# The second batch normalised by tiles of 128 tokens and turned by TensorE inside the first loop units; third batch's chunks, piece maxima and a ScalarE copy moved

## The edit

Batch 1 is no longer loaded by chunks. Its tokens are loaded at the start, tokens on the partitions, into `xt` and `moments` (both free until the third batch), and no moments of it go through DRAM. A tile of 128 tokens has five steps: `tile_norm` (VectorE, tensor_scalar of 128x512 float32 in place, two pointer scalars), `tile_high` (ScalarE copy to float16), `tile_low` (GpSimd subtraction, 128x512), `tile_turn` (TensorE, 8 transposes), `tile_copy` (ScalarE for even, VectorE for odd tiles, 128x1024 float16 from PSUM). The parts lie in a ring of 4 places that are free at that time. Tiles 0 and 1 are made before the loop (beside `values_in` t = 3 and t = 5), tile 0 is turned and tile 2 made right ahead of it, the others are made in units 2, 4, 6, 8 and 10 and turned in units 1 (tile 1), 4, 6, 8, 10, 12 and 14. `queries(1)` goes from unit 7 to 15, its DMAs from units 8 and 16 to 16 and 20. The third batch's stages, statistics and loads are moved; for b above 2 only chunk 2's `chunk_high` and `remainder` go from units 23, 24 to 24, 25. Three `piece_top` steps leave the units u = 1 of n = 3, 7, 11, and three are added in u = 2 of n = 4, 5, 9. The filling of `pt` and of the ones in `v` comes earlier.

```diff
-TOPS_AT, TOPS_SKIP, SPLITS_AT, SCALE_LATER = (1, 4, 7), ((1, 1), (2, 1)), (5, 7), 5
+TOPS_AT, TOPS_SKIP, SPLITS_AT, SCALE_LATER = (1, 4, 7), ((1, 1), (2, 1), (3, 1), (7, 1), (11, 1)), (5, 7), 5
+TOPS_TOO = ((4, 2), (5, 2), (9, 2))
...
-CHUNKS_AT = ((8, 11, 11, 12), (10, 11, 12, 14), (18, 22, 23, 24), (22, 25, 26, 27))
+CHUNKS_AT = ((8, 11, 11, 12), (10, 11, 12, 14), (18, 22, 24, 25), (22, 25, 26, 27))
 STAGES = ("center", "scale", "chunk_high", "remainder")
-THIRD_MOMENTS_AT, THIRD_LOADS_AT, THIRD_STAGES_AT = (2, 6), (2, 4), (0, 3, 4, 5)
-
-THIRD_STATS_AT, THIRD_LATER, THIRD_CHUNKS_AT = (6, 7, 11, 12), 10, (19, 21, 27, 29)
-
-SECOND_AT = {-2: (("center", 0), ("scale", 0), ("center", 1), ("center", 3)),
-             -1: (("chunk_high", 0), ("scale", 1), ("remainder", 0), ("center", 2)),
-             0: (("chunk_high", 1), ("scale", 2), ("remainder", 1), ("scale", 3)), 1: (("chunk_high", 2), ("remainder", 2)),
-             2: (("chunk_high", 3),), 3: (("remainder", 3), ("fill_ones", None))}
+
+THIRD_STATS_AT, THIRD_MOMENTS_AT, THIRD_LOADS_AT = (6, 7, 9, 10), (11, 13), (2, 5, 23, 25)
+THIRD_CHUNKS_AT = ((18, 20, 21, 22), (20, 22, 23, 24), (26, 28, 29, 30), (28, 30, 31, 32))
+
+RING = 4
+SECOND_TILES_AT = {3: 2, 4: 4, 5: 6, 6: 8, 7: 10}
+SECOND_TURNS_AT = {1: 1, 2: 4, 3: 6, 4: 8, 5: 10, 6: 12, 7: 14}
+SECOND_QUERIES_AT, SECOND_QUERIES_LOW_AT, SECOND_STACK_AT = 15, 16, (16, 20)
...
-            moments = [THIRD_LATER + unit for unit in THIRD_MOMENTS_AT]
-            chunks = [tuple(first + after for after in THIRD_STAGES_AT) for first in THIRD_CHUNKS_AT]
-            loads = THIRD_LOADS_AT + tuple(chunks[e][3] + 1 for e in range(EC - 2))
...
+    def make_tile(t):
+        add("tile_norm", t)
+        add("tile_high", t)
+        add("tile_low", t)
+
+    def turn_tile(t):
+        add("tile_turn", t)
+        add("tile_copy", t)
...
+        if t in (3, 5):
+            make_tile(t // 2 - 1)
         if t == TT - 1:
             add("max_rows", 0)
-        second_batch(t - TT)
+            add("fill_ones", 1)
     add("values_low", 0, TT - 1)
+    turn_tile(0)
+    make_tile(2)
...
-                if (g, u) == (0, 7):
+                if unit_index(n, u) == SECOND_QUERIES_AT or b and (g, u) == (0, 7):
                     add("queries", b + 1)
...
-            if n == 0:
-                second_batch(u)
+            second_tiles(unit_index(n, u))
...
-            if tops and u in TOPS_AT and (n, u) not in TOPS_SKIP:
+            if tops and (u in TOPS_AT and (n, u) not in TOPS_SKIP or (n, u) in TOPS_TOO):
...
+        xs_second = [place[:, :].rearrange("p (k e) -> p k e", k=TT // 2) for place in (xt, moments)]
+        ring = [piece_parts[:, 0], piece_parts[:, 1], parts[:, :, :],
+                turned[:, :, :, :].rearrange("p l e q -> p l (e q)")]
...
             def load_chunk(b, e):
 
-                if b > 1:
+                if chunk_index(b, e) < 2:
+                    sp.wait_ge(tile_low, 2 * (e + 1))
+                else:
                     sp.wait_ge(xn_done, chunk_index(b, e) - 1)
...
-                load_chunk(1, 0)
-                load_chunk(1, 1)
                 sp.dma_start(p32[:, 1, :, 0:OWN], a["mask_t"]).then_inc(mask_loaded, 16)
                 sp.dma_start(piece[:, :], a["mask_q"]).then_inc(mask_loaded, 16)
+                for pair in range(TT // 2):
+                    load_tokens(1, pair)
...
-                if b > 1:
+                if b > 2:
                     sp.wait_ge(scaled, chunk_index(b, 0))
+                else:
+                    sp.wait_ge(tile_low, TT)
...
+            def tile_turn(t):
+
+                use = USE["tile_turn", t]
+                take(use)
+                pe.wait_ge(tile_low, t + 1)
+                turn_parts(use, lambda l, e: ring[t % RING][:, l, e * P:(e + 1) * P])
...
+            def tile_high_(t):
+                act.wait_ge(tile_normed, t + 1)
+                if t >= RING:
+                    filled(USE["tile_turn", t - RING])
+                nc.scalar.activation(ring[t % RING][:, 0], tokens_of(t), ACT.Copy).then_inc(tile_high, 1)
+
+            def tile_copy(t):
+                if t % 2:
+                    return
+                filled(USE["tile_turn", t])
+                nc.scalar.activation(xn_v[:, 1, :, :, t * P:(t + 1) * P], turned_tile("tile_turn", t), ACT.Copy
+                                     ).then_inc(tile_copied[0], 1)
...
             def fill_probabilities():
 
-                pool.wait_ge(stats_done, 2 * TT)
+                for s in range(2):
+                    pool.wait_ge(first_low[s], TT // 2)
...
+            def tile_low_(t):
+                pool.wait_ge(tile_high, t + 1)
+                nc.gpsimd.tensor_tensor(ring[t % RING][:, 1], tokens_of(t), ring[t % RING][:, 0], ALU.subtract
+                                        ).then_inc(tile_low, 1)
...
+            def tile_norm(t):
+                dve.wait_ge(moments_done, 3 + t // (TT // 2))
+                nc.vector.tensor_scalar(tokens_of(t), tokens_of(t), tile_moments[:, 0, t:t + 1], tile_moments[:, 1, t:t + 1],
+                                        ALU.subtract, ALU.mult).then_inc(tile_normed, 1)
```

More of the change, by code:

```diff
@@ L126, in normalisation @@
             put(start + unit, "token_stats", b, pair)
-        if third:
-            moments = [THIRD_LATER + unit for unit in THIRD_MOMENTS_AT]
-            chunks = [tuple(first + after for after in THIRD_STAGES_AT) for first in THIRD_CHUNKS_AT]
-            loads = THIRD_LOADS_AT + tuple(chunks[e][3] + 1 for e in range(EC - 2))
-        else:
-            moments, chunks, loads = (MOMENTS_OUT_AT, MOMENTS_IN_AT), CHUNKS_AT, LOADS_AT
+        moments, loads, chunks = (THIRD_MOMENTS_AT, THIRD_LOADS_AT, THIRD_CHUNKS_AT) if third else \
+            ((MOMENTS_OUT_AT, MOMENTS_IN_AT), LOADS_AT, CHUNKS_AT)
         put(start + moments[0], "token_moments", b)
@@ L152, in keys, with second_tiles @@
             add("keys", n, half, part)
-    def second_batch(at):
-        for stage, e in SECOND_AT.get(at, ()):
-            add(stage, *(1, e)[:1 if e is None else 2])
+    def make_tile(t):
[5 more added lines that the diff above has]
+        add("tile_copy", t)
+    def second_tiles(unit):
+        for t, at in SECOND_TURNS_AT.items():
+            if at == unit:
+                turn_tile(t)
+        for t, at in SECOND_TILES_AT.items():
+            if at == unit:
+                make_tile(t)
     def first_split(first, last):
@@ L308, in timeline @@
                 add("values_low", b + 1, 2 * g + u // 6)
-            if (g, u) == (1, 0) and b + 1 < B:
+            if b + 1 < B and (unit_index(n, u) == SECOND_QUERIES_LOW_AT or b and (g, u) == (1, 0)):
                 add("queries_low", b + 1)
-            if (g, u) in STACK_QUERIES_AT and b + 1 < B:
-                add("queries_stack", b + 1, STACK_QUERIES_AT.index((g, u)))
+            for part in range(2):
+                if b + 1 < B and (unit_index(n, u) == SECOND_STACK_AT[part] or b and (g, u) == STACK_QUERIES_AT[part]):
+                    add("queries_stack", b + 1, part)
             for stage, at in TAIL.items():
@@ L1128, in output_c @@
                 last.then_inc(work_ready, 1)
-            run({"keep_busy": keep_busy, "weight_turn": weight_turn, "piece_turn": piece_turn, "first_turn": first_turn, "queries": queries, "keys": keys, "values_in": values_in, "max_chunk": max_chunk,
+            run({"keep_busy": keep_busy, "weight_turn": weight_turn, "piece_turn": piece_turn, "first_turn": first_turn, "tile_turn": tile_turn, "queries": queries, "keys": keys, "values_in": values_in, "max_chunk": max_chunk,
                  "max_rows": max_rows, "scores": scores, "values": values, "heads_turn": heads_turn,
@@ L1180, in chunk_high @@
                 act.wait_ge(scaled, k + 1)
-                if b >= 2 and e == 0:
+                if e == 0:
                     act.wait_ge(work_ready, USE["keys", (b - 1) * NG - 1, 1] + 1)
@@ L1335, in _ @@
             run({"masks": masks, "first_center": first_center, "first_high": first_high_, "first_copy": first_copy,
-                 "weight_high": weight_high, "keys_high": keys_high, "first_queries_stack": first_queries_stack, "chunk_high": chunk_high, "queries": queries, "keys": keys,
+                 "tile_high": tile_high_, "tile_copy": tile_copy, "weight_high": weight_high, "keys_high": keys_high, "first_queries_stack": first_queries_stack, "chunk_high": chunk_high, "queries": queries, "keys": keys,
                  "values_in": values_in, "max_rows": max_rows, "scores": scores, "keys_low_stack": keys_low_stack, "heads_copy": heads_copy,
```

146 lines of the change are left out of this document (66 added, 80 removed).

## The computation

```python
x = x + attention(layernorm(x))      # qkv projection, causal softmax, out projection
y = layernorm(x)                     # scan over the 8 batches, state c of 512 for each of 1024 tokens:
# f, i = sigmoid(y@wf.T + c@uf.T + bf), sigmoid(y@wi.T + c@ui.T + bi); g = tanh(y@wc.T + c@uc.T + bc); c = f*c + i*g
x = x + tanh(y @ wo.T + c_final @ uo.T + bo)
```

## Where the time went without the edit

| | |
|---|---|
| median of 3 runs | 797.5 us (795.5 to 799.06) |
| the profiled execution | 796.23 us, span of the slowest core (2) 794.0 us |
| the other cores' spans | 786.1 to 792.8 us |
| mean granted TensorE clock, core 2 | 0.982 |
| TensorE (PE) matmul busy | 730.3 us, 92% of the span |
| VectorE (DVE) / ScalarE (ACT) / GpSimd (POOL) busy | 532.2 / 462.8 / 390.4 us |
| the chain that ended last, by engine | PE 68%, DVE 10%, ACT 7%, issue 4%, DMA 4% |

### One profiled run, no edit

How to read it: one execution, slowest core, us unless ns; L and a number is a source line. 1 busy time by engine, 2 the same in 40 slices (tenths; PEclk the granted TensorE clock), 3 DMA queues, 4 the chain that set the end, 5 groups by cost and what they waited for, 6 DMA issues and landing times.

```text
span 794.0 us, 21283 instructions; the slowest of 8 cores (786.1 to 794.0 us)
## 1 busy us (share of the span) xinstructions
PE 730.3 (92%) x8327; PEld 464.0 (58%) x8327; DVE 532.2 (67%) x1241; ACT 462.8 (58%) x947; POOL 390.4 (49%) x379
## 2 busy tenths in 40 slices
PE   7997698879999989999999999999999899999992
PEld 3453454445555545555555555565555479999991
DVE  5889867757886887688687768665564318543445
ACT  3735466546766666588677667866765734422223
POOL 6147446747764774677487557733333434000003
PEclk9999899989999999999999999999999999999996
DMA  8755456764656467666957656535874330300002
GB/s 253 251 121 166 118 152 208 209 200 114 179 182 195 127 191 182 188 183 187 263 139 216 175 169 182 135 112 157 255 221 105 113 116 16 134 2 3 2 2 106
DMA packets 74659, 119.73 MB, mean 151 GB/s; under 512 B 26176, under 2 KB 37440, under 8 KB 72512
## 3 DMA queue, kind: packets, MB, share of 16 engines
q1 hardware_dynamic: 67072, 110.10, 47.2%
q10 hardware_dynamic: 7488, 8.27, 4.1%
HBM read 75.28 MB, written 14.74 MB: 113 GB/s over the span
## 4 chain that ended last, share of the span: by engine, by line
PE 68%; DVE 10%; ACT 7%; issue 4%; DMA 4%; POOL 2%; ACTq 2%; SPq 2%; POOLq 1%; DVEq 0%
PE ps L871 51%; PE ps L1037 6%; PE ps L1017 4%; PE ps L988 3%; PE ps L982 2%; ACTq L1256 1%; SPq L733 1%; DVE kstage L1596 1%; DVE xt L1577 1%; ACT xn L1184 1%; PE ps L882 1%; DMA v<-in_w_att 1%; ACT qs L1221 1%; DVE unmaxed L1627 1%; DMA moments_dram<-token_moments 1%
## 5 line engine op out<-in xcount | busy, mean ns | idle before, releaser
L1439 POOL TENSOR_TENSOR pt<-p,pt 128x512 f16<-128x512 f32 (+7 forms) x256 | 207.2, 816 | 223.1 <-ACT p L1238 217.3
L871 PE MATMUL ps<-xn,w_in 128*128 128x512 f16 (+1 forms) x1152 | 208.6, 326 | 2.7 <-DVE v L1601 2.3
L871 PE MATMUL ps<-w_in,xn 128*128 128x512 f16 x768 | 187.7, 383 | 4.4 <-POOL xn L1432 4.4
L1235 ACT ACTIVATE pt<-ps,exp_scale 128x512 f16<-128x512 f32 (+7 forms) x256 | 128.1, 501 | 49.9 <-PE ps L1019 44.5
L1238 ACT ACTIVATE p<-ps,exp_scale 128x512 f32<-128x512 f32 (+7 forms) x256 | 129.0, 504 | 10.0 <-POOL pt L1439 10.0
L871 PEld LDWEIGHTS ps<-xn,w_in 128*128 128x128 f16 x1152 | 88.4, 98 | 78.6 <-issue 12.4
L1037 PEld LDWEIGHTS ps<-v,pt 128*128 128x128 f16 x2048 | 94.1, 98 | 52.0 <-POOL pt L1439 4.6
L1627 DVE CUSTOM_DVE_ANT_0 unmaxed<-ps,mask_q,mx_from 128x512 bf16<-128x512 f32 x128 | 93.8, 748 | 42.2 <-PE ps L988 40.9
L871 PEld LDWEIGHTS ps<-w_in,xn 128*128 128x128 f16 x768 | 73.1, 98 | 80.8 <-POOL xn L1432 4.7
L1037 PE MATMUL ps<-v,pt 128*128 128x65 f16 x2048 | 104.7, 193 | 4.0 <-POOL pt L1439 2.3
L1017 PE MATMUL ps<-qs,ks 128*128 128x128 f16 (+7 forms) x1024 | 78.0, 195 | 10.2 <-ACT qs L1221 8.7
(11 more groups left out here) (149 smaller groups left out, 950.6 us busy)
## 6 DMA issues: line engine op xcount, KB each, us to landing
ks<-kstage SPq DMA_DIRECT2D x264, 64.0 KB, 2.3
piece<-in_w_ff SPq DMA_DIRECT2D x64, 256.0 KB, 4.6
xt<-in_x_t SPq DMA_DIRECT2D x26, 512.0 KB, 5.0
xs<-in_x_nat SPq DMA_DIRECT2D x24, 512.0 KB, 5.8
ff_dram<-piece_parts SPq DMA_DIRECT2D x32, 256.0 KB, 3.7
ks<-kstage ACTq DMA_DIRECT2D x120, 64.0 KB, 2.3
moments<-moments_dram SPq DMA_DIRECT2D x7, 1024.0 KB, 6.1
pt<-in_x_nat SPq DMA_DIRECT2D x8, 512.0 KB, 10.3
```

What stands on the lines that cost most here:

```text
L871: last = nc.tensor.matmul(out, lhs(x, e), rhs(y, e), start=start and e == 0 and k == 0, stop=stop and e == EC - 1 and k == len(PASSES) - 1 ...
L1235: nc.scalar.activation(pt_v[:, u, 0, :, u * OWN:NQ], bank, ACT.Exp, scale=exp_scale[:, 0:1])
L1439: nc.gpsimd.tensor_tensor(pt_v[:, u, 1, :, u * OWN:NQ], p32[:, count % 2, :, 0:NQ - u * OWN], pt_v[:, u, 0, :, u * OWN:NQ], ALU.subtract). ...
```

## On the chip

Run time went down by 1.7%.

The changed kernel takes 783.9 us, the one before 797.4 beside it: a ratio of 0.983, 95% interval 0.981 to 0.986, so about 1.7% less. The forecast of 781 is 2.9 us too low and the range holds the result. But some of the forecast's terms are wrong by more than that, and partly cancel.

The account below looks back on a forecast made before the run. TensorE fills 92% of the span, but VectorE's batch 1 chunk passes bound 66.8 to 95 us; 796.2 - 11.9 + 5.2 + 1.7 - 7.6 - 2.5 - 1.2 = 779.9, plus 1.3 for the median: 781.2 us, range 773 to 791.

Parts of the forecast that it names:

- groups n = 0 and 1: First two loop groups: n = 0 gains 11.9 us as batch 1's chunk work leaves, n = 1 loses 5.2.
- the 1.8 us of turns: Group n = 0: three added turns of eight transposes on TensorE, 3 x 0.6 us.
- the 0.5 of friction: Group n = 0: 0.5 us added because all five engines are fuller than in n = 1.
- TensorE is the bound there, so all of it counts: Group n = 1: four turns (2.4 us) and `queries(1)` (2.8) add in full, 16.3 to 21.5 us.
- the steps ahead of the loop: Ahead of the loop: two VectorE norms (2 x 0.54) and the turn of tile 0 (0.6) cost 1.7 us.
- the norm and GpSimd: Ahead of the loop: VectorE's second norm issues before GpSimd's `weight_low` 3, costing nothing more; bound 3.8 us if GpSimd is first.
- the third batch's term: Group n = 4: earlier load and remainder remove the unit 36 wait and low clock, gain 7.6 us, bounds 0 and 10.
- Rival 4: Loop turns: the tile chain stalls TensorE at each of seven turns, slower at 804.5 us; chance 0.07.
- Rival 2: Third batch: dense GpSimd pushes the fourth remainder past unit 36, the 7.6 us are not won, 789 us; chance 0.11.
- the prediction's own signs of being wrong: Loop: n = 1 to 3 outgrow turns and queries, TensorE waits over 2 us, or copy waits not shrinking some 2.5 us.
- chunk 2: Batches 3 to 7: `chunk_high` leaving unit 23 stops delaying the `max_rows` copy, gain 2.5 us, between 0 and 3.4.
- the piece maxima: Groups n = 7 and 11: VectorE is spared a 0.67 us pass ahead of max steps, gain 1.2 us.

Follow-up runs that it names:

- Experiment 9: Only the second batch's part of the change kept, third batch, chunk 2 and piece maxima as before the change: 787.2 us, ratio 0.991 to the kernel before.
- experiment 8: The changed kernel with the second norm placed behind GpSimd's `weight_low` 3 instead of ahead of it: 784.9 and 787.1 us, ratio 0.987.
- Experiment 4: The changed kernel with the third batch's four chunk stages and last two loads back in their units of before: 782.4 us, ratio 0.983.
- experiment 7: The changed kernel with chunk 2 of batches 3 to 7 back in units 23 and 24: 787.5 and 788.7 us in two runs.
- experiment 6: The changed kernel with all piece maxima back in their units of before: 781.3 us in one run.

## Review

### Why the prediction was right, and where not

**Right in its mechanism: groups n = 0 and 1.** The excess of n = 0 was VectorE's chunk work, and it went: −14.5 against −11.9. Neither the 1.8 us of turns nor the 0.5 of friction show; 16.7 us is near the lower end of the bounds given (16.3, turns hidden in waits). In n = 1 it is +7.6 against +5.2. On core 4 four waits between 86 and 105 us (0.91 for the `max_rows` copy, 0.57 for a max step, 1.01 for a copy out of the values' bank, 0.50 for the last turned tile, ahead of `queries(1)`) make 3.0 us there; "TensorE is the bound there, so all of it counts" was a lower end, not a value. The friction that the prediction put into n = 0 was in n = 1. The sum of both, −6.9, was forecast at −6.7; that it came so near is two misses of 2.5 us that cancel. Experiment 9, with this part alone, gives 8.0 us by the runs; the prediction's terms for it make 5.0. The difference is mostly the next point.

**Too dear: the steps ahead of the loop.** +1.7 forecast, −0.2 measured. The stretch from 40 to 66.8 us has TensorE busy for 26.77 us as before, but the turn of tile 0 stands behind `max_rows`, at 66.91, so it counts in n = 0; and the two norms do not push the max steps.

**Right: the norm and GpSimd.** The guess that VectorE is first held (0.16 us ahead), and experiment 8 shows the price of the other order, 2.9 us of start, against a bound of 3.8; by the ratios it is some 3 us of time, which the intervals do not separate from none. In the loop the norms cost little. Their eight durations (min, median, max in ns):

```profile
L1552 DVE TENSOR_SCALAR xt<-xt,tile_moments x4: 541/544/1470, 56.6 to 75.1; 128x512 f32<-128x512 f32 x4
L1552 DVE TENSOR_SCALAR moments<-moments,tile_moments x4: 534/540/765, 79.2 to 94.9; 128x512 f32<-128x512 f32 x4
```

One has 1470, one 765. Rival 4, a stalled tile chain, did not happen: no turn waits for `tile_low`.

**Wrong: the third batch's term**, −7.6 for n = 4. Experiment 4 gives the worth of the new places with the rest of the change in place: −4.2 in n = 4, +1.6 in n = 2, +2.6 in n = 3, nothing measurable in the time. The failed step is "That is two units (4 us) by place and more by the queue, so the wait and the low clock behind it should go". The wait did go. What was left out is whom the stages meet, and what stands behind them then: in the last unit but one of a group the scales of chunks 1 and 3 stand where GpSimd begins the remainders of chunks 0 and 2, and the `chunk_high` behind each is ahead of the `max_rows` copy. The old units are not free of this once the moments come earlier (experiment 4, chunk 0's scale beside chunk 1's centre), only cheaper by 2.6 us in n = 3. The prediction had used for the norms alone, and let the third batch's scales, VectorE instructions of 1.2 us with two inputs, move for nothing. The Trainium skill (SBUF — State Buffer, "Who interferes with whom") states that a VectorE instruction with two SBUF inputs contends with a GpSimd instruction that reads SBUF, too; the scale is such a one, and the pairs at 123.92 and 145.85 agree. Then the copy that the prediction had itself named, the 1.4 us for ScalarE's `max_rows` copy "since a `chunk_high` still stands in unit 31", doubled to 3, at both group starts where it had been 1.44 before. Rival 2 was right that the 7.6 us would not be won, but not in its cause: the fourth remainder was in time.

Three of the prediction's own signs of being wrong came. Groups n = 1 to 3 grew by 13.4 us, and turns and queries account for 5.2. TensorE waits of 3.00 and 2.93 us stand in the loop, where none over 2 was to be. The waits for the `max_rows` copy did not shrink by 2.5 us but went from 8.7 to 8.9 (slowest cores).

**Too small: chunk 2.** 2.5 forecast, 6.1 measured in groups 6 to 30 by experiment 7 (some 6 us by the ratios, from two runs), beyond the bound of 3.4. The waits for the copy came at the upper end of the bounds (3.4 us); the step missed the waits for max steps that come with them.

**Right alone, nothing in company: the piece maxima.** 1.2 us in n = 7 and 11 by the max step of the earlier trace rows. Taken alone that is about right: 1.6 us with chunk 2 in its old place (experiments 9 and 7). But in experiment 6 these groups stay short with the maxima where they were. Chunk 2's move takes the same waits away, so behind it this term is nothing; the sum had added the two as if they were independent. And "The added ones stand where no wait is: nothing, at most 0.7 each" is wrong in n = 4 and 5, which are 1.7 us longer with them than without. One row on the way there, in the change's timeline: VectorE stands still for a weight piece, which lands late, and its max steps queue behind.

```profile
159.74 0.69 DVE L1720 TENSOR_REDUCE piece_tops<-piece 128x1 f32<-128x512 f32 x1 [3.29 <-DMA piece<-in_w_ff]
...
161.62 0.39 PE L1010 MATMUL ps<-ks,qs 96*128 96x512 f16 x1 [1.06 <-DVE mxall L1660]
```

That this wait is the whole 1.7 us was not tried, and n = 4 varies by 2 us between cores.

**The sum.** In medians over the cores: ahead of the loop 1.9 better than forecast, n = 0 and 1 together 0.2 better, n = 2, 3 and 5 6.7 worse, n = 4 3.3 worse, groups 6 to 30 3.0 better. That makes 4.9 worse than the forecast −16.3, against 4.7 by the two spans. (By the medians of the runs the miss is 2.7: the median lay 1.3 above the profiled execution before the change, and 0.5 below it after.) The total came near by luck: chunk 2 and the steps ahead of the loop made good half of what the third batch lost. Open is n = 2, 15.3 us with the chunks in the places of before and 16.9 in the new ones: one core's rows show 1.44 us of it as the `max_rows` behind the scale of 2.57 us, and no run takes that meeting alone away.

### What to carry to other kernels

When a step moves in a kernel whose order is written by hand, price not only the queue that it leaves and its slack, but on which instruction of a neighbour it lands: here one scale that starts 0.05 us behind a GpSimd subtraction cost 5 us of a group, and moving by one unit the copy behind it, or the subtraction ahead of it, won that back. Look for what stands behind a delayed instruction on an in-order engine; a late load hurt through GpSimd's other subtractions, ScalarE and TensorE in turn, none of which needed its data yet. When two edits act on the same wait, do not add what each would win alone: the piece maxima were worth 1.6 us without chunk 2's move and nothing behind it. And read a group's length on all cores before a term is built on it: single groups differ by 2 to 5 us between the cores of one execution.
